# SyncE's order of transfers in a transformer layer: eight input buffers, and other places for a query tile, the edge constants and the output weights

## What was changed

The input ring has 8 buffers, one for each tile, instead of 4. The rotation table is issued after the last tile of `w_first` rather than ahead of the last input tile. The second key tile (r = 2) used to go out and come back before the second query tile (r = 3) went out; now both go out, the query tile comes back first, and the edge constants are issued ahead of the key tile's return. Output weights 4 and 5 are issued ahead of the last query tile's return. The zero-point and scale tables (`send_sz`, `scales`) follow that return, where they were ahead of the last query tile's way out. Output weights 6 and 7 come behind them.

```diff
-X_RING = 4
+X_RING = 8
@@
             for kt in range(KT):
                 load_x(kt)
                 load_w(kt)
-                if kt == KT - 2:
-                    sp.dma_start(rot[:, :], d["rot"]).then_inc(rot_in, 16)
+            sp.dma_start(rot[:, :], d["rot"]).then_inc(rot_in, 16)
@@
             for r in range(2):
                 send_in(r)
+            send_out(2)
+            send_out(3)
             for n in range(W_LOADS - 2, W_LOADS):
                 load_w(n)
-            for r in range(2, FIRST_ROPES):
-                send_out(r)
-                send_in(r)
+            send_in(3)
             for s in range(2):
                 sp.dma_start(edge_diag[s][:, :, :, :].rearrange("p j n w -> p (j n w)"), d["edge0"]).then_inc(edge_in, 16)
+            send_in(2)
+            send_out(4)
+            send_in(4)
             load_sz()
 
             for r in range(FIRST_ROPES, len(ROPES)):
                 send_out(r)
+                if r == len(ROPES) - 1:
+                    for kt in range(WO_RING, WO_RING + 2):
+                        load_wo(kt)
                 send_in(r)
                 if ROPES[r] in (("q", 4), ("q", 5)):
                     for kt in range(2):
                         load_wo(2 * (ROPES[r][1] - 4) + kt)
-                if ROPES[r] == ("q", 6):
-                    send_sz()
-                    sp.dma_start(scales[:, :], d["scales"]).then_inc(scales_in, 16)
-            for t in range(TILES):
-                for kt in range(2):
-                    load_wo(WO_RING + 2 * t + kt)
+            send_sz()
+            sp.dma_start(scales[:, :], d["scales"]).then_inc(scales_in, 16)
+            for kt in range(WO_RING + 2, KT):
+                load_wo(kt)
```

## What the kernel has to compute

```python
q = rope(x @ wq.T); k = rope(x @ wk.T); v = x @ wv.T          # heads of 32, keys repeated 4 times
scores = q @ k.T / sqrt(32), causal
chunk_max = scores.reshape(..., 32, 16).max(-1)                # 32 chunks of 16 keys
allowed = causal & (key in one of the 8 best chunks | key < 128 | key > query - 128)
x = layernorm(x + softmax(where(allowed, scores, NEG)) @ v @ wo.T)
W = (integer - zero[group]) * scale[group]                     # gate, up, down
x = layernorm(x + (silu(x @ gate) * (x @ up)) @ down)
```

## The kernel as it stood

| what | value |
|---|---|
| median of 3 runs | 331.09 us (329.01 to 331.39) |
| the profiled execution: its time, its slowest core's span | 327.93 us, 326.1 us |
| spans of the eight cores | 321.4 to 326.1 us |
| TensorE busy | 297.9 us (91%) |
| VectorE, ScalarE, GpSimd busy | 255.0 us (78%), 224.2 us (69%), 152.3 us (47%) |
| queue q1 (mostly SyncE's) | 27.84 MB, 31.0% of the 16 DMA engines |
| queue q0 (GpSimd's) | 22.02 MB, 37.7% |
| chain that ended last | PE 67%, DMA 14%, DVE 9%, SPq 3%, POOL 2% |
| of it by line | L1172 30%, L1187 15%, L917 8%, `k_turned<-rope_stage` 3%, `edge_diag<-edge` 1% |

### One profiled run, no edit

One profiled execution on the slowest core, in us unless ns is written; L12 is line 12 of the kernel. 1 busy time (PEld: TensorE's weight loads), 2 busy tenths in 40 slices (PEclk: granted clock), 3 DMA queues, 4 the chain that ended last, 5 costly groups with the idle time before them and its releaser, 6 DMA issues.

```text
span 326.1 us, 7242 instructions; the slowest of 8 cores (321.4 to 326.1 us)
## 1 busy us (share of the span) xinstructions
PE 297.9 (91%) x2745; PEld 229.3 (70%) x2745; DVE 255.0 (78%) x551; ACT 224.2 (69%) x516; POOL 152.3 (47%) x162
## 2 busy tenths in 40 slices
PE   8876979698998998999999999999999999999980
PEld 2432866485775665453698888888888888888870
DVE  2667658488799998975777888888888888888884
ACT  4654333135658888331679999989898888888881
POOL 4003650146247444402922968565656574647322
PEclk9999999799999999999999999999999999999996
DMA  7999664402577361999999999999999999500003
GB/s 184 274 280 252 196 169 97 139 0 72 161 241 167 70 265 20 162 205 195 187 196 198 195 180 200 192 201 183 201 194 188 213 189 201 131 1 2 0 2 130
DMA packets 19443, 51.64 MB, mean 158 GB/s; under 512 B 2328, under 2 KB 10136, under 8 KB 17560
## 3 DMA queue, kind: packets, MB, share of 16 engines
q0 software_dynamic: 2016, 22.02, 37.7%
q1 hardware_dynamic: 16960, 27.84, 31.0%
q10 hardware_dynamic: 432, 1.31, 1.3%
HBM read 70.27 MB, written 2.91 MB: 224 GB/s over the span
## 4 chain that ended last, share of the span: by engine, by line
PE 67%; DMA 14%; DVE 9%; SPq 3%; POOL 2%; issue 2%; ACT 1%; POOLq 0%; DVEq 0%; ACTq 0%
PE bank L1172 30%; PE bank L1187 15%; PE bank L917 8%; PE bank L1022 4%; DMA k_turned<-rope_stage 3%; DMA q_turned<-rope_stage 2%; DMA w_in<-w_first 2%; SPq L529 2%; DMA w_in<-w_second 2%; DMA x_space<-xT 2%; PE bank L1156 2%; PE bank L1003 2%; PE bank L977 2%; DVE chunk_max L1282 1%; DMA edge_diag<-edge 1%
## 5 line engine op out<-in xcount | busy, mean ns | idle before, releaser
L878 ACT ACTIVATE bank<-bank,scales_in_sbuf 128x256 f32<-128x256 f32 x318 | 128.8, 444 | 15.6 <-PE bank L1172 4.7
L1462 DVE TENSOR_TENSOR bank<-bank,scales_in_sbuf 128x512 f32<-128x512 f32 x173 | 119.9, 698 | 25.2 <-PE bank L1172 19.0
L1172 PE MATMUL bank<-q_stack,x_space 128*128 128x256 f16 x384 | 52.9, 273 | 0.1
L828 ACT ACTIVATE x_space<-bank 128x512 f32<-128x512 f32 (+2 forms) x48 | 24.7, 525 | 23.5 <-PE bank L1006 15.0
L1172 PEld LDWEIGHTS bank<-q_stack,x_space 128*128 128x128 f16 x384 | 37.1, 98 | 5.1 <-DVE bank L1462 0.4
L722 POOL CAST rope_stage<-k_stack 128x256 f16<-128x256 f32 x28 | 11.1, 395 | 58.5 <-PE bank L1187 40.8
L1172 PE MATMUL bank<-q_stack,wq_space 128*128 128x256 f16 x256 | 35.1, 272 | 0.0
L917 PE MATMUL bank<-x_space,wq_space 128*128 128x256 f16 x192 | 28.6, 279 | 4.1 <-DVE wq_space L1240 4.1
L1282 DVE TENSOR_REDUCE chunk_max<-bank 128x32 f32<-128x512 f32 x32 | 21.5, 684 | 8.5 <-PE bank L979 8.1
L917 PEld LDWEIGHTS bank<-x_space,wq_space 128*128 128x128 f16 x192 | 18.3, 100 | 13.1 <-DVE wq_space L1240 6.5
L1172 PEld LDWEIGHTS bank<-q_stack,wq_space 128*128 128x128 f16 x256 | 24.9, 98 | 3.1
(11 more groups left out here) (138 smaller groups left out, 584.9 us busy)
## 6 DMA issues: line engine op xcount, KB each, us to landing
x_space<-w POOLq DMA_DIRECT2D x6, 1536.0 KB, 25.2
w_in<-z_rows SPq DMA_DIRECT2D x14, 512.0 KB, 29.4
wq_space<-w POOLq DMA_DIRECT2D x4, 1536.0 KB, 21.5
w_in<-woT SPq DMA_DIRECT2D x8, 512.0 KB, 5.4
slot_space<-w POOLq DMA_DIRECT2D x2, 1536.0 KB, 17.4
kv_space<-w POOLq DMA_DIRECT2D x2, 1536.0 KB, 19.4
w_in<-w_late SPq DMA_DIRECT2D x8, 320.0 KB, 5.4
x_space<-xT SPq DMA_DIRECT2D x8, 256.0 KB, 5.7
```

The costliest lines, as they stand in the source:

```text
L828: nc.scalar.activation(probs[g % 2][:, heads[0]:heads[-1] + 1, at:to], bank[ST_BANKS[unit % 2]][:, 0:len(heads) * width].rearrange("p (j n ...
L878: last = nc.scalar.activation(part, part, ACT.Copy, scale=by[:, half:half + 1])
L1172: last = nc.tensor.matmul(halves[chain(i)][:, half, :], weights(i)[:, half * HID + g * P:half * HID + (g + 1) * P], x1s[a][:, g, :], start ...
L1462: nc.vector.tensor_tensor(halves[b], halves[b], over_tokens(by), ALU.mult).then_inc(dve_took, 1)
```

## A guess before measuring

It took transfers to bound the front and late edge constants to hold up the middle: 331.1 - 1 - 2.9 - 1.1 = 326.1 us, with 0.6 us given back 326.7 us; range 324.5 to 330.0.

## Measured

Run time went down by 1.3%.

| what | before | after |
|---|---|---|
| median, this comparison | 330.51 us (4 runs, 329.01 to 331.39) | 325.93 us (4 runs, 325.57 to 326.86) |
| the profiled execution, its slowest core's span | 327.93 us, 326.1 us | 325.57 us, 323.8 us |
| median, a second comparison on another chip | 330.2 us (7 runs, 327.93 to 332.25) | 324.44 us (4 runs, 324.32 to 324.63) |

The ratio is 0.987 with a 95% interval of 0.9825 to 0.9915, and 0.981 (0.9745 to 0.9872) in the second comparison: faster by 4.6 and 5.8 us.

A forecast was written before the change was run, and what follows sets the result against it.

The forecast's parts named there:

- three stretches: Rings of x and weights, about 1 us; late edge constants, 2.9 and about 1.1 us; output weights and last query tile, 0 us.
- TensorE's stall for the edge constants: Before TensorE's third unit of scores by key: constants landing near 51 us instead of 60.5 give back 2.9 us of idleness.
- the slow passes: TensorE after its idle time: eight projection passes take 1.91 us instead of 1.04; about 1.1 us was to come back.
- 2.9 and 1.1: Gains in us claimed around the edge wait: TensorE's idleness before its third unit of scores by key, and slow passes after.
- The order of the tiles: Middle stretch: second query tile and edge constants go ahead of the second key tile; no gain of its own named.
- What follows: After the edge wait: turned bias and fourth query tile's round trip hang on TensorE and shift with it; no separate size.
- The front: Rings of x and weights: the same bytes must land before the first key tile is rotated; only gaps gained, about 1 us.
- The output weights and tables: Output weights ahead of zero-point tables and the last query tile's return: no transfer the chain ends on is awaited, 0 us.
- The feared ways to slower: Tables late to the weight queue, or key traffic colliding with first query tile's return: 4 us wait, 334.5 us.
- The 0.6 us given back: Allowance for a partial wait elsewhere, no place named: 0.6 us added to the sum of 326.1 us, making 326.7 us.

## Review

### Why the prediction was right

The prediction gave 326.7 us from three stretches, a gain of 4.4 us; the kernel took 325.93 us beside 330.51, and 324.44 beside 330.2 in a second comparison. The gain is known to no better than 2.8 to 5.8 us in the first comparison, so the closeness of the number proves little by itself. Below, a figure with +- is the difference of mean core spans, taken over cores at full clock, with its standard error.

- **The main cause: TensorE's stall for the edge constants.** In the kernel before, SyncE issued these constants behind the return of the third query tile, so that they landed at 60.5 us on the slowest core, while VectorE had the values for the other half of that buffer at 53.7. TensorE waited 2.35 to 3.42 us for them on all eight cores (mean 2.84), and on seven of them came back at a granted clock of 0.50. The stretch from the first turned bias to the last is 4.1 us shorter in the changed kernel (73.1 to 69.0 us, mean of eight cores; between any two cores of before and after at least 3.3): TensorE is idle 2.9 us less in it and busy 1.3 us less for the same work, which is the slow passes (0.87 us in the first eight alone; in the kernel before, the seven cores with slow passes were busy 1.6 us longer in this stretch than the one without). The prediction had 2.9 and 1.1. It had the constants landing near 51 us, before they are wanted: they land at 50.3 to 52.7 us, on five of eight cores still after VectorE's values, but GpSimd is done with them at least 2.6 us before TensorE needs its result. With the constants alone moved ahead and nothing else, the wait vanished and the cores took 1.9 +- 0.7 us less on one chip and 3.0 +- 0.6 on another; with eight input buffers and the new places of the output weights and tables, but the tiles in their old order and these constants late again, idle times of 2.6 and 3.2 us came back on the two cores that can be compared, and the spans were those of before, 323.8 us, though on six spans only.
- **The order of the tiles: a term that the prediction did not price.** It took the earlier second query tile as part of one stretch and named no gain for it. With the constants moved and the tiles left in their old order, TensorE waited 0.58 to 2.27 us for this query tile instead, on five of six cores of one chip, but on one of eight of another (before: 0.26 to 0.85 us, on four of eight). The changed order takes this wait away. What that is worth in time is not shown: on the chip where both were run, the constants alone took 1.9 +- 0.7 us off and the constants together with the new order 2.0 +- 0.7; on the one where the constants alone gave 3.0 +- 0.6, the two together were not run.
- **What follows was said to shift with it, and the fourth query tile's return does not in full.** In the kernel before, four of eight cores waited for this tile at about 75 to 79 us, 0.19 to 0.59 us; in the changed kernel all eight wait for it at about 72 to 74 us, 0.23 to 1.23 us. In the mean of eight cores that is 0.5 us more (0.22 to 0.71), contained in the 69.0 us above; in the second execution of the changed kernel it is 0.57.
- **The front: about 1 us, and it was 0.7 with an error as large.** The prediction held that more input buffers help little where bytes bound the time. The last input tile is issued 3 us earlier, but the first key tile goes out only 0.7 us earlier in the mean (1.8 on the latest core); the kernel with only the eight input buffers and the later rotation table took 0.7 and 0.8 us less on two chips, each +- 0.7. By the first turned bias the mean gain is nothing again (51.7 us on both sides), while the latest core is still 1.4 us better (53.96 to 52.54 us). Since the metric is the slowest core, that would count, but it is not shown to be the front's: with the input buffers and the rotation table changed alone the latest core had its first turned bias at 55.5 us, beside 54.8 to 56.4 us in the kernels with the old front on the same chip.
- **The output weights and tables: 0, and it was 0.2 +- 0.7 us** with that part of the change alone. The last query tile now starts back 3.2 us after its way out instead of 7.0, but it was not waited for in either kernel. The feared ways to slower did not come. The tables have left their buffer by 108.3 us, and GpSimd's queue asks for that buffer at 121.7, 0.4 us after the last turned bias as before. The wait for the first query tile's return is no longer than before (mean 1.1 us before, 0.9 and 0.6 after). The price set on them does not follow from its own terms: 331.1 and a wait of 4 us make 335.1 us, not 334.5.
- **The 0.6 us given back, "for a partial wait elsewhere".** The term had no source; beside the 0.5 us for the fourth query tile, time was given back in a place that the prediction did not name, the feed-forward stage. There the DMA engines were busy 94 to 105% of every 15 us stretch from 160 to 265 us in both kernels, yet before no core waited for weights and the stage took 166.3 us on each; after, five cores of eight waited, 0.3 to 2.9 us, and took up to 169.9 us, and on the second chip two of eight. With half of the zero-point rows left out, 3.7 of 51.6 MB, no core of eight waited; the time was 323.55 us beside 324.44, which is not clear of noise (mean core span 0.2 +- 0.3 us less). That the transfers fill their engines is shown; why a core waits in one execution and not in another is not. No core waited in any profiled execution with input buffers, rotation table, output weights and tables as before (the kernel before, the constants alone twice, the constants and the tile order), while some did with the input buffers and rotation table changed alone (one of four cores at full clock, 0.41 us), with the output weights and tables moved alone (two of four, up to 0.78 us) and with both (one of two, 0.89 us in all). So these two parts are under suspicion, and the stretch that gave the 4 us is not. The Trainium skill, page "DMA: Bandwidth & Descriptors", section "Issuing engines are not separate DMA queues", says that transfers "will ultimately run on the same 16 DMA engines and interleave with each other, regardless of the engine that started them". The run with fewer rows is in keeping with it: the rows left out went through SyncE's queue, the weights go through GpSimd's, and the share of the 16 engines between 220 and 235 us fell from 1.01 to 0.95 while TensorE's wait for weights there went away.

What stays open: the parts one by one give 1.9 to 3.0, 0.7 and 0.2 us in the mean core, which makes 3 to 4 us with an error of about 1, beside 4.3 +- 0.5 for the whole on a chip where no part was run alone. There the median time fell by more than the mean core span (5.8 against 4.3 us), and the cores end closer together: the spans spread by 2.7 us (standard deviation) before and by 1.5 after. On the chip of the first comparison the changed kernel's spread by 2.4.

### What to carry to other kernels

A small constant at the end of an in-order queue waits for all the round trips ahead of it: look for the engine that stands waiting for a transfer of something that was known from the start, and issue it inside a wait that the queue has anyway. Before pricing such a move, ask which tile now stands behind it: here the constants alone traded a 2.8 us wait for one of up to 2.3 us on the next tile. And where a later stage keeps the DMA engines busy throughout, read every core of that stage and not the slowest alone: here five cores of eight waited for weights after the change and none before it.

### What was not expected of the hardware

The granted clock has a third value beside 0.50 and 1.00, 0.81, and TensorE gets it while it is busy, not after a pause. Busy time by window, core 4 of the kernel after:

```profile
17.00:20.00 3.00, 3.00 (x15) 1.42 (x13) 1.32 (x3) 1.17 (x5) 0.00 (x0) 0.81 0.98 333
```

Three products of 512 columns take 0.96 us on this core at 20.77 us, just behind this window and still at that clock, instead of 0.81 at the full clock (kernel before, core 6, 20.52 us). All eight cores of this execution had 0.81 to 0.83 in that window, and all eight of the kernel before had 1.00, which suggests that the fuller front is the cause. It need not be: the kernel with the old front and only the constants and tile order changed had 0.81 on its cores too (on core 0 from 20 to 32 us). Which executions are granted it was not tried, and the gain of the front, 0.7 us where the first key tile leaves and 0.0 at the first turned bias, may have been lost to it. The Trainium skill, page "TensorE: Matmul & The Clock Gate", section "Seeing it yourself", tells of a peak-current limit that takes a whole die to 13/16 of the clock. 13/16 is 0.81, so the value agrees. The whole die does not: in the second execution of the changed kernel, cores 0 and 1 had 0.81 from about 133 to 140 us and cores 2 and 3 of the same die had 1.00 there, each counted from its own start. The cores that were below full clock on the other chips had the same value: in the kernel with the constants alone, on the chip where it was run second, cores 2 and 3 had 0.81 all the way from the first to the last turned bias.
